# Row numbers ahead, residual rows by tile on ScalarE's queue, and the last group aggregated ahead of output and node tiles in a two-layer graph network

**Profile.** The page is one execution under the profiler, slowest core; times in us unless marked ns, Lnnn a source line. Parts: engine busy times, 40 slices in busy tenths (PEclk is TensorE's granted clock), DMA queues, the critical chain, the costliest instruction groups (busy, mean ns, idle before and its releaser), DMA issues.

```text
span 2390.1 us, 76057 instructions
## 1 busy us (share of the span) xinstructions
PE 2080.9 (87%) x20252; PEld 1492.0 (62%) x20252; DVE 1522.1 (64%) x5133; ACT 1263.0 (53%) x6585; POOL 1659.0 (69%) x1719
## 2 busy tenths in 40 slices
PE   6956888888888888888886999999999999999997
PEld 5745666666666666666664666666666666666665
DVE  4324776677777777777674666666666666666664
ACT  3414455555555555555552555555555555555554
POOL 3124777777777777777772777777777777777773
PEclk9988999999999999999996999999999999999998
DMA  7463444444444444444442344444444444444442
GB/s 175 160 155 87 116 121 124 113 121 124 123 124 124 124 120 121 122 121 121 117 120 60 97 109 104 106 103 106 108 108 107 108 107 105 104 104 106 108 106 71
DMA packets 268830, 272.26 MB, mean 114 GB/s; under 512 B 88529, under 2 KB 230986, under 8 KB 268656
## 3 DMA queue, kind: packets, MB, share of 16 engines
q0 software_dynamic: 82976, 147.77, 25.4%
q1 hardware_dynamic: 159268, 111.55, 16.5%
q10 hardware_dynamic: 26539, 12.40, 2.0%
HBM read 219.47 MB, written 52.05 MB: 114 GB/s over the span
## 4 chain that ended last, share of the span: by engine, by line
PE 80%; issue 10%; ACTq 1%; DMA 1%; ACT 0%; DVE 0%; SPq 0%; POOL 0%; POOLq 0%; DVEq 0%
PE aps L804 28%; PE wps L784 15%; PE wps L782 11%; PE tps L824 8%; PE tps L1094 6%; PE hps L777 3%; PE tps L825 2%; PE tps L1096 2%; PE aps L1120 1%; PE tps L1098 1%; ACTq L1374 1%; PE aps L1119 1%; DMA split_d<-rad_p 0%; PE aps L1110 0%; DMA accin<-acc 0%
## 5 line engine op out<-in xcount | busy, mean ns | idle before, releaser
L1017 POOL DMA_INDIRECT G<-table,idx x1662 | 1622.0, 976 | 594.2 <-issue 457.0
L804 PE MATMUL aps<-Pr,S 128*32 128x160 f32 (+1 forms) x13296 | 712.3, 337 | 133.1 <-issue 125.5
L804 PEld LDWEIGHTS aps<-Pr,S 128*32 128x32 f32 x13296 | 445.5, 110 | 319.1 <-issue 256.7
L791 DVE TENSOR_TENSOR Pr<-wps,G 128x288 f32<-128x288 f32 x1385 | 550.1, 446 | 0.0
L793 DVE TENSOR_TENSOR Pr<-wps,G 128x384 f32<-128x384 f32 x554 | 306.2, 553 | 374.0 <-PE wps L784 237.4
L784 PE MATMUL wps<-tp_sb,query 64*128 64x224 f32 x1662 | 391.3, 369 | 0.0
L1233 ACT ACTIVATE agg_sb<-aps 128x64 f32<-128x64 f32 x554 | 121.9, 220 | 430.9 <-PE aps L804 427.1
L1401 DVE TENSOR_TENSOR S<-eq,meta_sb 128x384 f32<-128x384 f32 x554 | 307.4, 555 | 41.9 <-PE aps L804 31.8
L784 PEld LDWEIGHTS wps<-tp_sb,query 64*128 64x128 f32 x1662 | 291.5, 188 | 62.4 <-issue 46.2
L809 ACT ACTIVATE agg_sb<-aps 32x32 f32<-32x32 f32 x1662 | 312.9, 188 | 19.4
L782 PE MATMUL wps<-fc_sb,hid 100*128 100x192 f32 x1662 | 319.6, 328 | 0.0
(11 more groups left out here) (138 smaller groups left out, 1790.8 us busy)
## 6 DMA issues: line engine op xcount, KB each, us to landing
query<-query_t SPq DMA_DIRECT2D x139, 192.0 KB
G<-table,idx POOLq DMA_INDIRECT x1662
rad<-split_d SPq DMA_DIRECT2D x417, 54.0 KB
accin<-acc SPq DMA_DIRECT2D x138, 113.8 KB
acc<-sums SPq DMA_DIRECT2D x554, 20.0 KB
acc<-zero POOLq DMA_DIRECT2D x20, 400.0 KB, 3.6
acc<-zero ACTq DMA_DIRECT2D x69, 113.8 KB
split_d<-rad_p SPq DMA_DIRECT2D x70, 108.0 KB
```

The source lines that it names most:

```text
L791: return dve.tensor_tensor(out_p[:, :, col:col + 3 * V1].rearrange("p c (d v) -> p c d v", d=3), w[:, :, w_col:w_col + V1].unsqueeze(2).br ...
L804: return nc.tensor.matmul(out_ap, s_ap, p_ap[:, cols], start=start, stop=stop, tile_position=tile)
L1017: pool.indirect_dma_start(out=G[:, j, c, :], out_offset=None, in_=table[n][:, :], in_offset=bass.IndirectOffsetOnAxis(ap=idx[:, j, c:c + 1 ...
```

**Timings so far.**

- time, median of 3 runs: 2402.67 us (2400.47 to 2408.41)
- the profiled execution's own time: 2391.7 us
- its span: 2390.1 us
- TensorE busy (matmul): 2080.9 us, 87%
- VectorE, GpSimd, ScalarE busy: 1522.1 us (64%), 1659.0 us (69%), 1263.0 us (53%)
- chain that ended last: TensorE 80%, issue 10%, ScalarE's queue 1%, DMA 1%

**Reference program.**

```python
h = relu(layernorm(x)); x = x + L0(h, node_vec1, src, dst, edge_attr_4, edge_attr_12)
h = relu(layernorm(x)); x = x + L1(h, src, dst, edge_attr_64, edge_attr_4)

# L0 (L1 has the same shape, with more products and weights edge_query @ tp_weight)
h0, h1 = s @ W_l1_0 * z, v @ W_l1_1 * z             # node rows, gathered by edge
w  = silu(edge_features @ W_fc1) @ W_fc2            # weights of each edge
e0, e1 = h0[src], h1[src]
m  = products of w, e0, e1 and y = edge_attr_4
ns, nv = segment_sum(m, dst)                        # sums by destination node
out = skip(s, v) * z + (ns, nv) @ W_l2 * z
```

**Modification.**

- In the first phase SyncE loads the scalar weights of the nodes and ScalarE's queue the vector weights; `z1` is loaded there too, on SyncE's queue behind the first two batches; VectorE copies the first four groups' row numbers (`idx`) at the end of the first phase.
- The three loads and stores at the head of ScalarE's main phase are gone. `load_x1` loads one tile of `X1` in each quad of layer 0 on ScalarE's queue, two quads ahead of its use; `zero_next` runs in the quad of its own number instead of four quads later.
- SyncE reads the row numbers of a quad's windows together, ahead of the four stores.
- In the drain of a layer TensorE runs `aggregate` of the last group right after the transposes of the group before it; `output` of the quad before, the last `output` and the remaining node tiles follow. ScalarE, VectorE and SyncE have their order changed to match.

```diff
...
@@ -228,11 +231,15 @@
 
         NODE_LOADS, OUTPUT_LOADS = 8, 7
 
-        def load_node_weights(eng, n, w_in):
-
-            a0, b0, a1, b1, _, _ = node_and_output_weights(n)
+        def load_scalar_weights(eng, n, w_in):
+
+            a0, b0 = node_and_output_weights(n)[0:2]
             eng.dma_start(ra[n][:, 0:S0], a0).then_inc(w_in, 16)
             eng.dma_start(ra[n][:, S0:2 * S0], b0).then_inc(w_in, 16)
+
+        def load_vector_weights(eng, n, w_in):
+
+            a1, b1 = node_and_output_weights(n)[2:4]
             for c in range(3):
                 rows = slice(c, 3 * (V1 - 1) + c + 1, 3)
                 eng.dma_start(rb[n][rows, c * V1:(c + 1) * V1], a1).then_inc(w_in, 16)
@@ -330,8 +337,11 @@
                 d_chain = sem("d_chain")
 
                 def sync_setup(sp):
-                    sp.wait_ge(zeroed, 1)
-                    load_node_weights(sp, 0, w_in[0])
+                    load_scalar_weights(sp, 0, w_in[0])
+
+                def scalar_setup(act):
+                    act.wait_ge(zeroed, 1)
+                    load_vector_weights(act, 0, w_in[0])
 
                 def sync_next(sp):
@@ -340,7 +350,8 @@
                     sp.dma_start(tp_sb[:, :], tp_w).then_inc(f_in, 16)
                     load_output_weights(sp, 0, u_in[0])
                     sp.wait_ge(zeroed, 7)
-                    load_node_weights(sp, 1, w_in[1])
+                    load_scalar_weights(sp, 1, w_in[1])
+                    load_vector_weights(sp, 1, w_in[1])
                     load_output_weights(sp, 1, u_in[1])
 
                 def sync_end(sp):
@@ -463,12 +474,15 @@
                     dve.wait_ge(chk_t, 1)
                     dve.tensor_reduce(out=worst1[:, :], in_=tps[0:1, 0:FG], op=ALU.max, axis=AX.X).then_inc(chk, 1)
                     dve.wait_ge(chk, 2)
+                    dve.wait_ge(big_in, 80)
+                    for j in range(QUAD):
+                        dve.tensor_copy(idx[:, j, :], src_sb[:, j * CHUNKS:(j + 1) * CHUNKS]).then_inc(first_idx, 1)
                     dve.tensor_scalar(flag[:, :], worst1[:, :], 0.0, None, ALU.is_le)
 
                 node_phase(X, {"gpsimd": gpsimd_setup, "tensor": tensor_setup, "tensor_end": tensor_end,
                                "vector": vector_setup, "vector_weights": vector_weights, "vector_end": vector_end,
                                "vector_early": radial_weight_parts, "vector_late": vector_late,
-                               "sync": sync_setup, "sync_next": sync_next, "sync_end": sync_end, "gpsimd_end": gpsimd_end})
+                               "scalar": scalar_setup, "sync": sync_setup, "sync_next": sync_next, "sync_end": sync_end, "gpsimd_end": gpsimd_end})
 
 
         def node_phase(X, beside):
@@ -534,11 +548,15 @@
                             sp.wait_ge(row_done, (q + 1) * BATCH)
                             sp.dma_start(table[n][rows, :].rearrange("(t p) f -> p t f", p=P), rows2[:, b, :, :]).then_inc(rows_out[b], 16)
                             sp.dma_start(xs[rows, :].rearrange("(t p) f -> p t f", p=P), x_batch(q)).then_inc(xs_out, 16)
-                    rolled(sp, NBATCH // 2, batches, tail=2)
+                    batches(0)
+                    sp.wait_ge(zf_out, 16)
+                    sp.dma_start(z1[:, :], z_flat[0:NTILE * TR].rearrange("(t p) -> p t", p=TR)).then_inc(z1_in, 16)
+                    with sp.Fori(1, NBATCH // 2) as i:
+                        batches(i)
                     for b in range(2):
                         sp.wait_ge(rows_out[b], 8 * NBATCH)
                     sp.wait_ge(xs_out, 16 * NBATCH)
-                    sp.wait_ge(zf_out, 16)
+                    sp.wait_ge(z1_in, 16)
                     beside["sync_end"](sp)
 
                 @block.gpsimd
...
@@ -870,10 +888,12 @@
                                 else:
                                     sp.dma_start(query[:, h, :], query_t[:, e0]).then_inc(e.edge_in[h], 16)
 
-                            def store_sums(i, j):
+                            def first_row(i, j):
+                                return sp.value_load(base_sb[0:1, bass.ds(QUAD * i + j, 1)], min_val=0, max_val=NPAD - WIN)
+
+                            def store_sums(i, j, start):
 
                                 before = 2 * (j // 2) + j % 2 - 2 if j >= 2 else j + 2
-                                start = sp.value_load(base_sb[0:1, bass.ds(QUAD * i + j, 1)], min_val=0, max_val=NPAD - WIN)
                                 to = acc[n][j % 2, bass.ds(start, WIN), :]
                                 waits_alone(sp, e.sum_done, i + 1, 1)
                                 waits_alone(sp, e.sum_out[before], 16 * (i + 1) if j >= 2 else 16 * i, 16)
@@ -930,8 +950,9 @@
                                 if n == 0 and more_edges:
                                     load_edges(i + 1, 1)
                                 if within(i - 1, 0, NQUAD):
+                                    starts = [first_row(i - 1, j) for j in range(QUAD)]
                                     for j in range(QUAD):
-                                        store_sums(i - 1, j)
+                                        store_sums(i - 1, j, starts[j])
                                 if n == 1 and more_edges:
                                     load_edges(i + 1, 1)
                                 if n == 0 and within(i + 3, 0, NQUAD):
@@ -948,16 +969,16 @@
                                 last = NTILE - 1
                                 windows_stored(last - 2)
                                 load_sums(last - 2)
+                                starts = [first_row(NQUAD - 2, j) for j in range(QUAD)] + [first_row(NQUAD - 1, j) for j in range(LAST)]
                                 for j in range(QUAD):
-                                    store_sums(NQUAD - 2, j)
-                                store_tile(last - 3)
+                                    store_sums(NQUAD - 2, j, starts[j])
+                                for j in range(LAST):
+                                    store_sums(NQUAD - 1, j, starts[QUAD + j])
                                 windows_stored(last - 1)
                                 load_sums(last - 1)
-                                for j in range(LAST):
-                                    store_sums(NQUAD - 1, j)
                                 windows_stored(last)
                                 load_sums(last)
-                                for t in range(last - 2, last + 1):
+                                for t in range(last - 3, last + 1):
                                     store_tile(t)
 
                             def chunk(m):
...
@@ -1012,7 +1040,10 @@
                             def gather(i, j):
                                 g = QUAD * i + j
 
-                                waits_alone(pool, e.idx_done, g + 1, 1)
+                                if n == 0 and isinstance(g, int) and g < QUAD:
+                                    pool.wait_ge(first_idx, g + 1)
+                                else:
+                                    waits_alone(pool, e.idx_done, g + 1 - (QUAD if n == 0 else 0), 1)
                                 for c in range(CHUNKS):
                                     pool.indirect_dma_start(out=G[:, j, c, :], out_offset=None, in_=table[n][:, :],
                                                             in_offset=bass.IndirectOffsetOnAxis(ap=idx[:, j, c:c + 1], axis=0)).then_inc(e.gathered[j], 16)
@@ -1023,7 +1054,7 @@
                                         gather(i, j)
 
                             def windowed():
-                                rolled(pool, NQUAD, quad)
+                                rolled(pool, NQUAD, quad, head=2)
 
                             def chunk(m):
                                 waits_alone(pool, e.c_in, loads_per_chunk * (m + 1), loads_per_chunk)
@@ -1145,18 +1176,20 @@
                             def drain(then):
                                 last, t = NSUP - 1, NTILE - 1
                                 transposes(last - 1, (last - 1) % 2)
+                                if n == 0:
+                                    node_transposes(t - 3, last)
+                                    pe.wait_ge(n_row, t - 3)
+                                aggregate(NQUAD - 1, 0)
                                 output(NQUAD - 2)
-                                if n == 0:
-                                    for u in (t - 3, t - 2):
-                                        tile(u, last)
-                                    pe.wait_ge(n_row, t - 1)
-                                aggregate(NQUAD - 1, 0)
                                 transposes(last, last % 2, NQUAD - 1)
                                 output(NQUAD - 1)
+                                if n == 0:
+                                    node_project(t - 3, NSUP)
+                                    for u in (t - 2, t - 1):
+                                        tile(u, NSUP)
```

(80 more changed lines are left out.)

**Effect.** Change in run time: -3.4%.

The changed kernel takes 2322.39 us (median of 4 runs, 2321.14 to 2322.45) against 2403.91 us before (4 runs, 2400.47 to 2408.41): 81.5 us less, a ratio of 0.9659, 95% interval 0.9641 to 0.9676. The forecast was 2366 us, 2354 to 2379 us. The direction was right; the gain is more than twice as large.

The account below looks back on a forecast made before the run. It took TensorE to bound the layers, with something else ending last where the change acts. Gains of 28 + 8 + 2 + 1 less 3 gave 36 us, taking 2402.7 to about 2366 us, range 2354 to 2379 us.

Parts of the forecast that it names:

- The entry of the main phase: Head of ScalarE's main phase: without issuing z1, X1 and zeros, the feature split comes at 157 us, about 28 us saved.
- within the layers TensorE sets the pace: In both layers: TensorE bounds the time, being 80% of the chain of waits; no gain was priced there.
- 3 us for added issues: 69 tiles: an added load issue, its wait and a VectorE wait cost 3 us, as ScalarE and VectorE have slack.
- The weights on two queues: First microseconds of the kernel: loading weights on two queues may save 1 us.
- 8 us at the passage: Passage to layer 1: last aggregation starts some 9 us earlier, layer 1's first gather about 8 us earlier.
- 2 us at the end: Kernel end: the last aggregation no longer waits behind an output of 2.50 us, saving about 2 us.
- a little: Passage to layer 1: node tiles following one by one through a single row buffer give back a little; no separate size.

**Why the prediction was right in direction and wrong in size.**

**The main cause, and what the prediction left out.** By the two traces 69.7 us were gained, and two changes make most of it. The entry of the main phase, which the prediction had priced, brought the first aggregation 30.8 us forward. The other part it did not price at all, and it is the main shown cause of the gain beyond the forecast: the change moves SyncE's four reads of window rows ahead of the four stores of a quad. The body of layer 1 fell with it from 1067.6 to 1049.3 us. With that edit alone in the kernel before it took 1043.4 us, and with that edit alone undone in the changed kernel 1075.9 us; TensorE's granted clock was 0.99 or 1.00 in all four. So the reads were worth 18 to 27 us in layer 1. In whole times the edit alone took the kernel before from 2430.3 to 2356.3 us in one set of runs (ratio 0.9677, 0.9624 to 0.9730), and undoing it cost 33 us (2355.3 us in that set, against 2322.4 us in another); these hold differences of clock and of the sets beside the reads.

**The step that failed.** The prediction said that within the layers TensorE sets the pace, since the chain of waits was 80% TensorE, and so it looked only at the places where TensorE stood still; for the layers it charged 3 us for added issues. The two bodies became 34.7 us shorter, 18.3 us of it in layer 1, where the granted clock was the same. A chain that runs along TensorE does not say that TensorE has no bubbles that another engine makes. The page of before had the sign of it among its costliest groups, VectorE's additions of the returned sums (busy, mean ns | idle before, releaser):

```profile
L1436 DVE TENSOR_TENSOR X<-accin,X 91x160 f32 (+1 forms) x138 | 44.3, 321 | 148.9 <-DMA accin<-acc 148.8
```

Before these 138 additions VectorE stood idle for 148.8 us until the load of the sums landed. That is 2.2 us in each quad of layer 1, on the engine that feeds TensorE its products. Followed back, the load waits in SyncE's program behind the four stores, with a read of 268 ns and its register work between each two, about 0.6 us; taking the reads out shortened the four stores from 4.28 to 3.08 us, 0.4 us for each of the three reads between them. And the sums wait for the aggregation of those products. By the timelines it is a loop, and what comes off it comes off every quad until another limit is met.

The Trainium skill, in "Perfetto Trace Analysis", § Identifying the Most-Contended Engine, says that the busy share of matmuls is not a good measure of how close a kernel is to the roofline. No run here measures the roofline; in the traces that share hardly told the two kernels apart, 87% and 89%, while what TensorE's work waited for changed.

**Why the layers gained no more.** The gathers run without a pause of more than 0.3 us at twelve a quad. Between 1500 and 2250 us the kernel before issued 585 of them, the changed kernel 595, the changed kernel with the reads put back 580: 15.38, 15.13 and 15.52 us a quad. The gathers and the additions in that stretch, before and then after:

```profile
L1017 POOL DMA_INDIRECT G<-table,idx x585 | 572.4, 978 | 178.2 <-issue 161.4 <-DVE idx L1413 16.8
...
L1436 DVE TENSOR_TENSOR X<-accin,X 91x160 f32 x98 | 31.4, 321 | 97.9 <-DMA accin<-acc 97.9
```

```profile
L1048 POOL DMA_INDIRECT G<-table,idx x595 | 570.3, 958 | 181.3 <-issue 166.1 <-DVE idx L1442 15.2
...
L1467 DVE TENSOR_TENSOR X<-accin,X 91x160 f32 x98 | 31.1, 318 | 15.2 <-DMA accin<-acc 15.2
```

VectorE's wait for the sums fell from 97.9 us in that stretch to 15.2 us. In its place its products now wait for gathered rows, which they did not before (us, times, longest):

```profile
DVE Pr L812 <- DMA G<-table,idx: 83.8, 44, 2.7
```

A gather of the usual length starts every 1.25 us, so 15.0 us a quad is an estimate of the floor, and the changed kernel is within 1% of it. How the loop held up the gathers before is not shown: GpSimd's recorded waits for VectorE's row numbers are alike (16.8 and 15.2 us), and the difference stands in the length of single gathers, 978 against 958 ns in the mean.

**The entry: right mechanism, gain close.** The prediction said that three issues at the head of ScalarE's main phase (z1, all of X1, the zeros) held up the split of the features, worth 28 us. The first aggregation came 30.8 us earlier, although the first phase ended 5.1 us later; the entry itself became 35.9 us shorter. Putting X1 and the zeros back at the head cost 25.8 us (2348.1 us, one execution, in another set). What the prediction missed is that a blocked queue was only half: with all of X1 loaded at once and nothing behind it, the first aggregation still came 16.4 us later, because the small transfers before TensorE's first weights ran beside 4 MB of other data. In "DMA: Bandwidth & Descriptors", § Issuing engines are not separate DMA queues, the Trainium skill says that transfers of all issuing engines share the same DMA engines and interleave; this agrees: X1 was on ScalarE's queue, and the store of the split on SyncE's took 7.7 us in place of 2.1 us from its issue to the row that waited for it.

**The first phase: wrong sign.** The weights on two queues were to save 1 us. TensorE did begin 3 us earlier, yet the phase ended 5.1 us later: ScalarE waited 15.8 us, not 6.2 us, for the first table store. Which of the moved transfers holds that store was not tried.

**The passage and the end: mis-sized.** The prediction gave the earlier aggregation 8 us at the passage and 2 us at the end. Measured were 2.0 and 2.2 us by the traces, and with the order of both drains put back the kernel took 2327.5 us, 5.1 us more, in another set. The aggregation did move 6.8 us ahead. But two node tiles that had run in its place now follow it, and four tiles share one row buffer: 14.1 us from the first row to the last. The prediction named this as "a little" given back; it was 4.8 of the 6.8 us.

**The added issues.** The 3 us charged for the tile loads of X1 in layer 0 can't be seen: with X1 loaded at once its body took 1045.6 us, with the tile loads 1045.2 us.

**What stays open.** In layer 0 the share of the reads is not shown. Its body became 16.4 us shorter, but the granted clock rose from 0.98 to 1.00, and TensorE was busy 930.6 us before and 918.1 us after with the same work. Where the clock was 1.00 in both, a quad took 15.33 and 15.23 us, about 7 us over the layer. At 0.98 the body took 1055.2 us with the reads put back, and 1054.1 us with the reads ahead and only the drains' order put back. VectorE's wait for the sums fell here as well, from 62.7 to 7.1 us, and gave little. Whether the reads have a part in the clock was not tested. The parts undone one by one, 33.0, 25.8 and 5.1 us, add up to 63.9 of the 81.5 us, across different sets of runs; the rest, with z1 and the row numbers of the first gathers, was not separated.

**What to carry to other kernels.**

Ahead of a change, look for groups whose idle time is ended by a DMA in every turn of the loop, even on an engine that isn't the busiest, and follow that DMA back through the issuing engine's program: if it comes round to the waiting engine, each instruction on that way can cost its time once a turn. What taking it off gains ends at the next limit: in layer 1 the reads were worth 18 to 27 us, while in layer 0 the same wait nearly vanished and a quad became 0.1 us shorter. Register reads for addresses belong ahead of the wait for the data, not between the stores. And an operation moved out of the way is not gone: what then runs behind it can end last.

**What the runs showed of the hardware.**

- A store's issue on SyncE takes 0.315 us, but with a row read between each two, a read of 268 ns and the register work after it, the four stores of a quad took 4.28 us in place of 3.08 us. The Trainium skill, in "Runtime: NRT & Kernel Launch", § Instruction fetch mechanics, gives about 200 ns for a register load from HBM; here the load is from on-chip memory and takes 268 ns, and about as long again goes into the instructions around it (two of 152 ns and one of 18 ns).
- Behind a 4 MB load of 6279 rows on the same queue, whose own issue took 0.61 us, the issue of two stores of zeros of 156 KB each took 18.4 and 8.9 us, and ScalarE ran nothing meanwhile; with the load and no stores behind it ScalarE was free.
- TensorE's granted clock fell to the lower level (1.2 of 2.4 GHz) for short stretches within layer 0 in some runs. The mean over its body was 0.98 in the kernel before, in the changed kernel with the reads put back and in that with the drains' order put back, and 1.00 in the changed kernel and in the kernel before with the reads ahead, in this order:

```profile
202.00:1263.00 1061.00, 930.60 (x10171) 692.23 (x10169) 758.57 (x2708) 577.89 (x2663) 797.72 (x819) 0.98 0.46 120
```

```profile
171.00:1226.00 1055.00, 931.84 (x10168) 694.51 (x10165) 755.10 (x2712) 580.30 (x2667) 798.32 (x821) 0.98 0.48 125
```

```profile
174.00:1228.00 1054.00, 936.74 (x10170) 694.28 (x10168) 756.93 (x2706) 574.33 (x2666) 791.32 (x821) 0.98 0.48 125
```

```profile
172.00:1216.00 1044.00, 918.08 (x10168) 682.40 (x10160) 755.81 (x2704) 573.94 (x2664) 792.12 (x821) 1.00 0.47 126
```

```profile
209.00:1254.00 1045.00, 920.93 (x10168) 685.28 (x10168) 758.98 (x2705) 572.68 (x2664) 794.35 (x819) 1.00 0.47 122
```

  The stall at the entry alone doesn't bring them: the kernel before with the reads ahead kept that stall and had 1.00. What sets these stretches off was not found. The columns are the window, its length, busy us of TensorE, its weight loads, VectorE, ScalarE and GpSimd, the clock, the DMA share and GB/s.
- The kernel before varied from 2391.7 us (mean granted clock 0.971) to 2446.71 us (0.943) over the sets of runs, the changed kernel by 1.3 us in its four.
